# Normed source rows kept in SBUF between two stages of a graph network, and gather indices taken from the chip

### What does this kernel compute?

```python
edge_index = jnp.stack([src, dst])
h = jnp.maximum(_layernorm(x, axis=-1), 0.0)
x = x + _L0_gnn_ref(h, edge_index, edge_weight1, ...)
h = jnp.maximum(_layernorm(x, axis=-1), 0.0)
x = x + _L1_gnn_ref(h, edge_index, L1_gnn_W, L1_gnn_a)
...
def _L1_gnn_ref(x, edge_index, W, a):
    h = x @ W.T
    src, dst = (edge_index[0], edge_index[1])
    a_src = a[0, :OUT_DIM]
    a_dst = a[0, OUT_DIM:]
    e = jax.nn.leaky_relu(h[src] @ a_src + h[dst] @ a_dst, ALPHA)
    seg_max = jax.ops.segment_max(e, src, num_segments=num_nodes)
    exp_e = jnp.exp(e - seg_max[src])
    denom = jax.ops.segment_sum(exp_e, src, num_segments=num_nodes)
    attention = exp_e / denom[src]
    h_prime = jax.ops.segment_sum(attention[:, None] * h[src], dst, num_segments=num_nodes)
    return jax.nn.elu(h_prime)
```

### What was edited?

The normed source rows of all edges stay in one SBUF tile of 128 x 392 x 64 floats (100 KB of each partition), which the logit stage writes and the mixing stage reads; `HS` and `PSRC`, their stores and their loads are gone. So that the layout is that of the mixing stage, the logit stage takes two chunks of 512 in each step, four edges of either on a partition, in place of eight consecutive ones. The gathers take their indices from `C["at"]`. The loops of the logit stage on GpSimd, VectorE and ScalarE and that of VectorE in the mixing stage are written out.

```diff
 # stage b, sync
-                sp.dma_start(by_chunk(T["PSRC"]), C["at"][:, 0, :].rearrange("p (n j) -> p n j", j=J)).then_inc(s_ps, 16)
                 flow(sp, [(1, extras), (1, starts)], slots=SL)
-                sp.wait_ge(s_ps, 16)
 # logit_block, sync
-                if old:
-                    sp.wait_ge(s_g[k], NG * q)
-                sp.dma_start(ix[k][:, :], words_by(T["PSRC"], n, K)).then_inc(s_ix[k], 16)
                 if old:
                     sp.wait_ge(s_xs, n - SL + 1)
-                sp.dma_start(xb[k][:, :, :, :], rows_by(T["XSD"], n, K).rearrange("p j (s d) -> p j s d", s=2)
-                             ).then_inc(s_ld[k], 16)
-                sp.dma_start(d1[k][:, 1, :, :], rows_by(T["D1"], n, K)).then_inc(s_ld[k], 16)
+                for u in range(2):
+                    sp.dma_start(xb[k][:, u * J:(u + 1) * J, :, :].rearrange("p j s d -> p j (s d)"),
+                                 rows_of_two(T["XSD"], n)[:, u, :, :]).then_inc(s_ld[k], 16)
+                sp.dma_start(d1[k][:, 1, :, :].rearrange("p (u j) d -> p u j d", u=2), rows_of_two(T["D1"], n)).then_inc(s_ld[k], 16)
 # logit_block, gpsimd
-                hold(pool, s_turn, (s_ix[k], 16 * (q + 1)))
                 if old:
                     hold(pool, s_turn, (s_xs, n - SL + 1))
                 for j in range(K):
                     nc.gpsimd.indirect_dma_start(
                         d1[k][:, 0, j, :], None, T["D1"],
-                        bass.IndirectOffsetOnAxis(ap=ix[k][:, j:j + 1], axis=0)).then_inc(s_g[k], 16)
-            flow(pool, [(0, gather)], total=NB, slots=SL)
+                        bass.IndirectOffsetOnAxis(ap=C["at"][:, 0, n * K + j:n * K + j + 1], axis=0)).then_inc(s_g[k], 16)
+            flow(pool, [(0, gather)], total=NB, slots=SL, looped=False)
 # logit_block, vector
-                dve.wait_ge(s_ld[k], 32 * (q + 1))
+                dve.wait_ge(s_ld[k], 48 * (q + 1))
-                    last = v.tensor_tensor(pr[:, i, :, :], hn[k][:, i, :, :], wb, ALU.mult)
+                    normed_rows = hs[:, n * K:(n + 1) * K, :] if i == 0 else hn[k][:, :, :]
+                    last = v.tensor_tensor(pr[:, i, :, :], normed_rows, wb, ALU.mult)
-            flow(dve, [(3, logits), (1, norm)], total=NB, slots=SL)
+            flow(dve, [(3, logits), (1, norm)], total=NB, slots=SL, looped=False)
 # logit_block, scalar
                 if old:
-                    act.wait_ge(s_hs[k], 16 * q)
                     act.wait_ge(s_e, n - SL + 1)
                 for g in range(2 * K):
-                    last = nc.scalar.activation(hn[k][:, g % 2, g // 2, :], xs[k][:, g // 2, g % 2, :],
-                                                ACT.Relu, bias=sm[:, 5, g:g + 1], scale=sm[:, 4, g:g + 1])
+                    to = hn[k][:, g // 2, :] if g % 2 else hs[:, n * K + g // 2, :]
+                    last = nc.scalar.activation(to, xs[k][:, g // 2, g % 2, :], ACT.Relu, bias=sm[:, 5, g:g + 1], scale=sm[:, 4, g:g + 1])
                 last.then_inc(s_hn, 1)
-                act.wait_ge(s_hn, n + 1)
-                act.dma_start(rows_by(T["HS"], n, K), hn[k][:, 0, :, :]).then_inc(s_hs[k], 16)
-                act.dma_start(words_by(T["SL"], n, K), st[k][:, 0, :]).then_inc(s_es[k], 16)
-                act.dma_start(words_by(T["TL"], n, K), st[k][:, 1, :]).then_inc(s_es[k], 16)
-            flow(act, [(3, store), (1, normed)], total=NB, slots=SL)
+                act.dma_start(words_of_two(T["SL"], n), st[k][:, 0, :].rearrange("p (u j) -> p u j", u=2)).then_inc(s_es[k], 16)
+                act.dma_start(words_of_two(T["TL"], n), st[k][:, 1, :].rearrange("p (u j) -> p u j", u=2)).then_inc(s_es[k], 16)
+            flow(act, [(3, store), (1, normed)], total=NB, slots=SL, looped=False)
 # mix_block, sync and vector
-                for dst, src in ((hs[k][:, :, :], rows(T["HS"], n)), (al[k][:, :], words(T["AL"], n)),
+                for dst, src in ((al[k][:, :], words(T["AL"], n)),
                                  (kp[k][:, :], line(T["KEEP"], n, D)), (dd[k][:, :, :], rows(T["D1"], n))):
                     sp.dma_start(dst, src).then_inc(s_ld[k], 16)
-                dve.wait_ge(s_ld[k], 64 * (q + 1))
+                dve.wait_ge(s_ld[k], 48 * (q + 1))
-                v.tensor_tensor(mg[k][:, :, :], hs[k][:, :, :], bcast(al[k][:, :], D), ALU.mult).then_inc(s_mg, 1)
+                v.tensor_tensor(mg[k][:, :, :], hs[:, n * J:(n + 1) * J, :], bcast(al[k][:, :], D), ALU.mult).then_inc(s_mg, 1)
-            flow(dve, [(4, result), (2, sums), (1, product), (3, negative)], slots=SL)
+            flow(dve, [(4, result), (2, sums), (1, product), (3, negative)], slots=SL, looped=False)
 # program
+        with ExitStack() as inner:
+            kept = Mem(nc, inner, "k")
+            hs = kept.sb("hs", [P, NCH * J, D])
+            logit_block(nc, T, C, hs)
+            weigh_edges(nc, T, C)
+            mix_block(nc, T, C, hs)
```

More of the change, by code:

```diff
@@ L732, in gat_block @@
         s_g, s_xb, s_ext, s_start, s_st, s_xst = (m.sems(x, SL) for x in "g xb ext start st xst".split())
-        s_ps = m.sem("ps")
         names = "sq bs bc ln hn hT h z zs zt xl s ed ex den rec sum o div oE turn pturn spturn clear chz ch1 ch3 ch4 tail at"
@@ L1272, in _, with logit_block @@
                 act.wait_ge(s_st[k], 16 * chunks_of(k, SL))
-def logit_block(nc, T, C):
+def logit_block(nc, T, C, hs):
     with ExitStack() as ctx:
@@ L1285, in logit_block @@
         slots = range(SL)
-        ix = [m.sb(f"ix{k}", [P, K], I32) for k in slots]
         d1 = [m.sb(f"d1{k}", [P, 2, K, D]) for k in slots]
@@ L1289, in logit_block @@
         xs = [m.sb(f"xs{k}", [P, K, 2, D]) for k in slots]
-        hn = [m.sb(f"hn{k}", [P, 2, K, D]) for k in slots]
+        hn = [m.sb(f"hn{k}", [P, K, D]) for k in slots]
         pr = m.sb("pr", [P, 2, K, D])
@@ L1294, in logit_block @@
         sm = m.sb("sm", [P, 6, 2 * K])
-        s_ix, s_g, s_ld, s_hs, s_es = (m.sems(x, SL) for x in "ix g ld hs es".split())
+        s_g, s_ld, s_es = (m.sems(x, SL) for x in "g ld es".split())
         s_xs, s_f, s_hn, s_e, s_ch, s_che, s_turn = (m.sem(x) for x in "xs f hn e ch che turn".split())
@@ L1365, in normed @@
                 if old:
-                    act.wait_ge(s_hs[k], 16 * q)
                     act.wait_ge(s_e, n - SL + 1)
                 for g in range(2 * K):
-                    last = nc.scalar.activation(hn[k][:, g % 2, g // 2, :], xs[k][:, g // 2, g % 2, :],
-                                                ACT.Relu, bias=sm[:, 5, g:g + 1], scale=sm[:, 4, g:g + 1])
+                    to = hn[k][:, g // 2, :] if g % 2 else hs[:, n * K + g // 2, :]
+                    last = nc.scalar.activation(to, xs[k][:, g // 2, g % 2, :], ACT.Relu, bias=sm[:, 5, g:g + 1], scale=sm[:, 4, g:g + 1])
                 last.then_inc(s_hn, 1)
-                act.wait_ge(s_hn, n + 1)
-                act.dma_start(rows_by(T["HS"], n, K), hn[k][:, 0, :, :]).then_inc(s_hs[k], 16)
             def store(n, k, q, old):
                 act.wait_ge(s_e, n + 1)
-                act.dma_start(words_by(T["SL"], n, K), st[k][:, 0, :]).then_inc(s_es[k], 16)
-                act.dma_start(words_by(T["TL"], n, K), st[k][:, 1, :]).then_inc(s_es[k], 16)
-            flow(act, [(3, store), (1, normed)], total=NB, slots=SL)
+                act.dma_start(words_of_two(T["SL"], n), st[k][:, 0, :].rearrange("p (u j) -> p u j", u=2)).then_inc(s_es[k], 16)
+                act.dma_start(words_of_two(T["TL"], n), st[k][:, 1, :].rearrange("p (u j) -> p u j", u=2)).then_inc(s_es[k], 16)
+            flow(act, [(3, store), (1, normed)], total=NB, slots=SL, looped=False)
             for k in slots:
-                act.wait_ge(s_hs[k], 16 * chunks_of(k, SL, NB))
                 act.wait_ge(s_es[k], 32 * chunks_of(k, SL, NB))
@@ L1601, in _, with mix_block @@
                 sp.wait_ge(s_st, 16)
-def mix_block(nc, T, C):
+def mix_block(nc, T, C, hs):
     with ExitStack() as ctx:
@@ L1610, in mix_block @@
         four = range(SL)
-        hs = [m.sb(f"hs{k}", [P, J, D]) for k in four]
         al = [m.sb(f"al{k}", [P, J]) for k in four]
@@ L2198, in table @@
         T[name] = nc.dram_tensor(f"t_{name}", shape, dt, kind="Internal").ap()
-    for name in ("SCAT", "POS", "PSRC", "KSRC", "KDST"):
+    for name in ("SCAT", "POS", "KSRC", "KDST"):
         table(name, [EP], I32)
@@ L2213, in program @@
     table("HR", [EP, D])
-    for name in ("D1", "D2", "D3", "HS", "AG", "X3", "HN3"):
+    for name in ("D1", "D2", "D3", "AG", "X3", "HN3"):
         table(name, [EP, D])
@@ L2237, in program @@
         mlp_block(nc, T, C)
-        logit_block(nc, T, C)
-        weigh_edges(nc, T, C)
-        mix_block(nc, T, C)
+        with ExitStack() as inner:
[4 more added lines that the diff above has]
+            mix_block(nc, T, C, hs)
         relation_block(nc, T, C)
```

### Where does the old version spend its time?

How to read it: one execution, slowest core, us unless ns; L and a number is a source line. 1 busy time by engine, 2 the same in 40 slices (tenths; PEclk the granted TensorE clock), 3 DMA queues, 4 the chain that set the end, 5 groups by cost and what they waited for, 6 DMA issues and landing times. The chain is left out here.

```text
span 7675.5 us, 83863 instructions
## 1 busy us (share of the span) xinstructions
PE 4362.3 (57%) x13024; PEld 2486.0 (32%) x13024; DVE 5871.7 (76%) x17612; ACT 2803.9 (37%) x6882; POOL 4505.0 (59%) x4321
## 2 busy tenths in 40 slices
PE   0003777764656666777300589886886888885000
PEld 0001333332333334666200345673332444442000
DVE  4504999996877777676677899886887888887886
ACT  0002444443222222555444100013554555554555
POOL 2777776674777776555577100005664777773776
PEclk9998655566887786555555799757997555555555
DMA  6002444445333332111599200358885555554554
GB/s 180 3 1 50 93 92 90 91 91 71 84 80 81 80 81 56 38 38 38 85 119 119 33 4 2 88 152 115 156 154 111 109 108 108 105 107 95 166 171 136
DMA packets 905929, 687.03 MB, mean 90 GB/s; under 512 B 595425, under 2 KB 744702, under 8 KB 905180
## 3 DMA queue, kind: packets, MB, share of 16 engines
q1 hardware_dynamic: 517168, 403.39, 19.6%
q0 software_dynamic: 137984, 138.92, 17.9%
q10 hardware_dynamic: 250600, 143.02, 6.2%
HBM read 491.06 MB, written 227.24 MB: 94 GB/s over the span
## 5 line engine op out<-in xcount | busy, mean ns | idle before, releaser
L799 POOL DMA_INDIRECT b_xg<-t_H,c_at x784 | 885.0, 1129 | 310.7 <-issue 238.0
L1787 POOL DMA_INDIRECT f_dg<-t_D,c_at x392 | 376.9, 961 | 1155.7 <-POOLq L179 958.2
L799 POOL DMA_INDIRECT g_xg<-t_D,c_at x784 | 807.1, 1029 | 367.2 <-issue 242.0
L799 POOL DMA_INDIRECT a_xg<-t_XL,c_at x784 | 827.4, 1055 | 313.5 <-issue 234.2
L2175 POOL DMA_INDIRECT out<-n_yo,c_at x392 | 431.0, 1099 | 259.0 <-issue 116.1
L1135 POOL DMA_INDIRECT t_RANK<-m_place,m_at x392 | 383.3, 978 | 316.9 <-DMA m_place<-t_POS 216.8
L440 POOL DMA_INDIRECT t_XL<-su_pos,su_scatx x392 | 390.1, 995 | 245.6 <-DMA t_XL<-in_nodes 126.4
L1320 POOL DMA_INDIRECT l_d<-t_D,l_ix x392 | 402.3, 1026 | 185.1 <-issue 119.7
L935 ACT ACTIVATE a_hn<-a_xg,a_sm 128x64 f32<-128x64 f32 x784 | 269.9, 429 | 408.7 <-DVE a_sm L675 407.7
L1369 ACT ACTIVATE l_hn<-l_xs,l_sm 128x64 f32<-128x64 f32 x784 | 265.0, 426 | 292.4 <-DVE l_sm L675 260.0
L2154 ACT ACTIVATE n_h<-n_x,n_sm 128x64 f32<-128x64 f32 (+1 forms) x800 | 269.4, 426 | 209.9 <-DVE n_sm L675 209.9
(11 more groups left out here) (446 smaller groups left out, 14166.2 us busy)
## 6 DMA issues: line engine op xcount, KB each, us to landing
a_start<-t_START SPq DMA_DIRECT2D x98, 256.0 KB, 3.9
t_XSD<-a_xg SPq DMA_DIRECT2D x98, 256.0 KB, 4.2
t_H<-a_oE ACTq DMA_DIRECT2D x98, 256.0 KB
b_start<-t_START SPq DMA_DIRECT2D x98, 256.0 KB
l_xb<-t_XSD SPq DMA_DIRECT2D x49, 512.0 KB
f_rl<-t_REL SPq DMA_DIRECT2D x49, 512.0 KB
g_xb<-t_XSD SPq DMA_DIRECT2D x98, 256.0 KB
g_start<-t_START SPq DMA_DIRECT2D x98, 256.0 KB, 3.8
```

Of the source, the lines that this page charges most:

```text
L799: nc.gpsimd.indirect_dma_start(xg[k][:, j, i, :], None, table, bass.IndirectOffsetOnAxis(ap=C["at"][:, i, n * J + j:n * J + j + 1], axis=0 ...
L1787: nc.gpsimd.indirect_dma_start(dg[k][:, u, j, :], None, T["D2"], bass.IndirectOffsetOnAxis(ap=C["at"][:, 0, (2 * n + u) * J + j:(2 * n + u ...
```

### How long did it take before?

| | |
|---|---|
| time, median of three runs | 7675.21 us |
| profiled execution, its own time | 7677.3 us |
| its span | 7675.5 us |
| logit stage: first and last start of a gather | 3735.7 and 4268.3 us |
| logit stage, 3800 to 4200 us: busy VectorE, ScalarE, GpSimd | 288.6, 195.5, 298.5 us |
| the same: busy share of the DMA engines | 0.94, of it 0.64 gathers |
| logit stage, last two sums of VectorE, start to start | 8.1 us (4267.88 and 4276.01) |
| mixing stage: first and last product | 4880.3 and 5214.7 us |
| mixing stage, 4890 to 5200 us: busy TensorE, VectorE; DMA share | 276.5, 249.3 us; 0.54 |
| stage b: first and last start of a gather | 1858.6 and 2981.3 us |
| busy share of the DMA engines, 1870 to 1885 us and 1950 to 2900 us | 1.28 and 0.38 |

### Faster or slower?

About level: a run takes 0.39% more time than it did.

The kernel after takes 7705.28 us (median of eight, 7695.06 to 7715.34) against 7676.36 us of the kernel before beside it (median of eight, 7668.54 to 7679.47): ratio 1.0039, 95% interval 1.0028 to 1.0050. It is slower by 0.39%, where 7653 us was forecast. The profiled execution took 7690.98 us with a span of 7689.2 us, less than any of the eight, so its stages understate the loss.

A forecast was written before the change was run, and what follows sets the result against it. GpSimd's gather issue was taken to bound the logit stage, VectorE's chain the mixing stage. About 16 us less in the first and 6 in the second took 7675 to 7653 us, 8 in 10 between 7626 and 7670.

The forecast's parts named there:

- The sums' stores fall into twice as many pieces of 16 bytes: Logit stage: logit and target stores split into twice as many pieces, now of 16 bytes; no term in the sum.
- the way to the other side: Logit stage: unrolled code and 16-byte stores slow each chunk pair by 0.6 us, 29 us, giving 7682 us; slower: chance 0.06.
- Most of the 11.7 us of waits for indices goes: Logit stage: GpSimd's 11.7 us of index-tile waits mostly go with the index loads; the wait for VectorE's sum takes some back.
- the dropped store of rows shortens the tail by 4 us: Logit stage: without the 256 KB store per chunk pair, gathers land sooner behind their issue; tail perhaps 4 us shorter.
- The floor of 392 gathers at 1.245 us: Logit stage: GpSimd issues 392 gathers one after the other at 1.245 us apiece, needing 488 us of 533.
- The stretched gathers stay: Logit stage: about 32 us of stretching stays, as VectorE does the same work; if busy DMA engines caused it, up to 32 us more goes.
- The DMA engines are 94% busy, so a dropped store relieves them: Logit stage: DMA engines are busy 94%; dropping the 256 KB store per chunk pair relieves them, so gathers land sooner.
- The mixing stage wins 6 us: Mixing stage, VectorE the chain: most of the 7.5 us products wait for loads and a little loop overhead go, 6 us.
- The index spill ahead of stage b counts for nothing: Before the second attention stage: the spill occupies DMA engines some 20 us, but GpSimd issues there without waiting; nothing counted.

### Why was the prediction wrong?

**The main cause.** The forecast was 22 us less, 16 of them in the logit stage and 6 in the mixing stage; the kernel became 29 us slower and its logit stage 36.2 us longer. After the change the logit stage takes two chunks of 512 edges in a step, so a partition holds four neighbouring sums of either chunk in place of eight, and the two sums of each edge go to DRAM in 512 pieces of 16 bytes a step in place of 256 of 32 bytes. These pieces are the whole loss. The change as made gave a ratio of 1.0039 (1.0028 to 1.0050) to the kernel before, and 1.0037 (1.0024 to 1.0049) on a second chip; with only the stores put back to 32-byte pieces the kernel came to 0.9988 (0.9979 to 0.9997) on another chip, and 0.9987 (0.9977 to 0.9997) on the second. There the medians were 7655.75 us before, 7681.65 after and 7646.66 with 32-byte pieces: the 16-byte pieces cost 35.0 us and the rest of the change wins 9.1. The kernel before with only its stores cut to 16-byte pieces came to 1.0091 (1.0077 to 1.0104).

**How it costs time.** On one chip the logit stage, from the first gather to the end of the last sum, took 539.1 us before, 574.0 after and 540.9 with 32-byte pieces. Of the 34.9 us, 21.0 are in the pace of the gathers (first to last start 522.5 and 543.5 us), 13.9 in the tail behind the last one (16.6 and 30.5 us), where the gathers and loads already issued are still landing: the DMA engines were 70% busy from 4270 to 4280 us, when the last gather had been issued at 4266.5, and 6% busy in the kernel before from 4260 to 4270 us, with the last gather at 4254.6. The stores themselves fill 2.5% of the DMA engines' time; what grows is the time of the gathers' packets, 0.49 us of an engine beside the 16-byte stores and 0.17 us beside the 32-byte ones. With 16-byte pieces, gathers and loads land late, VectorE waits for them and for its sums to be stored, and GpSimd waits for VectorE to free a buffer: 22.8 us in all, against 0.3 before. The packet's time is a sign of this and no measure of it: it was 0.41 us in the kernel before, beside stores of rows and of 32-byte sums, and GpSimd was not held up.

**The size makes the loss, the number scales it.** 512 pieces of 32 bytes a step gave 0.9998 (0.9989 to 1.0007) with a stage of 537.8 us, so as many pieces of twice the size do not bring the loss. 256 pieces of 16 bytes gave 1.0006 (0.9997 to 1.0016) on the same chip, medians 7648.79 and 7653.77 us. The two intervals overlap, but all eleven executions with 16-byte pieces (7649.81 us and more) took longer than eight of the eleven with 32-byte pieces (up to 7649.63 us), so something of the cost is left with half the number: 5 us by these medians, or 14 us by the ratio against 256 pieces of 32 bytes on another chip (0.9988), and 35 us for 512 such pieces. The 558.7 us come from one of the slower executions; in it the gathers kept their pace, 521.3 us to the last start, and the excess lies in the 37.4 us behind it. That 512 pieces of 32 bytes came to 0.9998 and 256 of them to 0.9988 leaves room for a small cost of the number at 32 bytes too, but these intervals overlap as well. In every kernel here the 16-byte pieces of neighbouring partitions also lie side by side in DRAM, two in 32 bytes; whether the size of a piece matters, or that two of them share such a stretch, was not tried. Why a write of 16 bytes is dear and one of 32 is not, no run shows. The Trainium skill, "DMA: Bandwidth & Descriptors", section "Specifications", puts the limit below which a write becomes a read-modify-write at 512 bytes; that puts both sizes on the slow side and does not tell them apart, so the measurement decides. The same page, "How a descriptor splits into AXI transactions", gives a beat of 32 bytes; the step seen here lies between half a beat and a whole one, which fits but was not tested with other sizes. Its section "Queues, rings and completion order" says that a transfer's semaphore increment lands only after every earlier write of that DMA engine, across its queues. Gather packets that grow from 0.17 to 0.49 us beside slow stores would fit with that; no run separates it from the engine simply being held.

**The sums' stores fall into twice as many pieces of 16 bytes, given no price.** This is the step that failed. The prediction named it in half a sentence, left it out of the sum, and gave it, with the written-out code, 0.6 us for each pair of chunks as the way to the other side, at a chance of 6%. It cost 34.9 / 49 = 0.71 us for each pair in the stage. So the price of that way was near, and what failed was to leave it out of the sum and to think it unlikely: with it the forecast would have been 7682 us, a loss. The written-out code cost nothing that shows: with stores and loads in the old pieces, and all else of the change in place, the ratio was 0.9987 (0.9978 to 0.9996).

**Most of the 11.7 us of waits for indices goes, and the dropped store of rows shortens the tail by 4 us.** Wrong also without the stores' loss. On the second chip the kernel before had no wait for indices inside the stage, and its tail of 16.6 us became 16.5 with 32-byte pieces; the stage took 539.1 us and then 540.9. So 16 us were forecast for this stage and none was there to win: a second step that failed, and it is most of why the change without its 16-byte pieces won 9 us and not 22. The 11.7 us were seen in one execution and not in the other. The floor of 392 gathers at 1.245 us, 488 us, with some 34 us of stretching above it, was reached before the change, and GpSimd's pace (522.5 and 524.4 us to the last gather) was the same with the DMA engines 91% and 51% busy.

**The stretched gathers stay.** Right: they average 1031, 1024 and 1036 ns in the kernels before, after and after with 32-byte pieces on one chip, while a gather packet's time on the DMA engines runs from 0.17 to 0.49 us. So the busy DMA engines do not cause them. What does, no run shows.

**The DMA engines are 94% busy, so a dropped store relieves them.** The relief is real but bought nothing: the share fell from 91% to 51% with 32-byte pieces, and the gathers kept their pace. A share of 94% was also no proof of a limit, for it counts packets that are held as busy: the same gathers moved the same bytes at 60.5% and at 25.5% of the engines' time. Which of the dropped transfers freed them was not tried.

**The mixing stage wins 6 us.** Right in kind and near in size: from its first to its last product it went from 334.4 to 327.1 us, and on the second chip from 331.4 to 327.8.

**The index spill ahead of stage b counts for nothing.** It may count for something: the gathers of stage b took 1122.7 us before and 1114.4 after, 1122.0 and 1114.0 on the second chip. The whole difference stands in shorter gathers, 8.3 us less busy time for the 784 of them (885.0 and 876.7 us). But six other profiles without the spill had 1106.1 to 1123.3 us, and a third one with it 1123.0, so the gain is uncertain, and what shortens the gathers of GpSimd, which never waits there, is open.

So with the stores in 32-byte pieces the change is worth 0.12 to 0.13%, 9 to 10 us, against 22 forecast: about 4 to 7 us of it in the mixing stage, the logit stage nothing. Stage b was 10.5 us shorter in the one profile that compares it on one chip, and the stages behind the mixing stage 6.6 us longer for no known reason, so the rest is not settled. The 16-byte pieces turn that into a loss of 0.39%.

### What carries over to other kernels?

When a layout changes, write down the size of the contiguous run of every transfer that touches it, the smallest ones first: 8 KB of sums a step decided this result against 256 KB of rows. Test a small store by padding its pieces, not only by counting them. When a cost has been named and priced, put it into the sum. A short wait that one trace shows may be absent in the next one (11.7 us and 0 here). Subtract only stage lengths taken on one chip, and look first where the profiled execution stands among the others of its kernel.

### What did the runs show of the hardware?

- Stores of 16-byte pieces beside indirect gathers: 512 a step cost 33.1 us over 49 steps against 256 of 32 bytes (574.0 and 540.9 us), 1.3 ns for each of the 25,088 pieces when spread over them, though their own packets fill only 2.5% of the engines' time. 256 of 16 bytes a step cost far less: 5 us by the medians, against 512 of 32 bytes.
- The time recorded for a gather packet of 1 KB on a DMA engine depends on which stores run beside it: 0.41 us beside stores of rows and 32-byte sums, 0.49 us beside 16-byte sums, 0.17 us beside 32-byte sums alone.
- The chips or occasions differ by nearly as much as the effect: the unchanged kernel had medians from 7651 to 7676 us, and its logit stage 554.1 and 539.1 us in two profiles.
